# Hybrid network on eight cores: the Mamba scan's input product is made by ScalarE and TensorE instead of VectorE, and the instruction order is a new one

## The chip, the cores and the metric

One Trainium2 chip, eight NeuronCores. Each core computes one of eight sequences (512 tokens of 128 features), and no core speaks to another. The metric is device time in microseconds (us) of the slowest core; a profiled execution also gives its span, from the first to the last instruction of that core.

## The reference

The network is a chain of blocks: a bidirectional Mamba block, a mixture of eight experts, linear attention, the experts again, retention, a block of non-causal attention and experts, a causal attention, and the block of non-causal attention and experts again. Only the first block is touched by an edit of the computation's form. For each of the two directions it is

```python
delta = jax.nn.softplus(dt @ W_dt + b_dt)              # [T, Di], Di = 256
A = -jnp.exp(A_log)                                    # [Di, N], N = 16
dA = jnp.exp(delta[..., None] * A)
dBx = delta[..., None] * Bm[:, :, None, :] * xp[..., None]
def step(h, inp):
    dAt, dBxt, ct = inp
    h = dAt * h + dBxt
    return (h, jnp.einsum('bdn,bn->bd', h, ct))
```

`dt`, `Bm` and `Cm` are 64, 16 and 16 columns of one projection. So for each of the 16 states n there is a decay exp(delta·A_n), an input product (delta·xp)·B_n, a scan over the 512 tokens, a product with C_n, and a sum over n.

## The kernel before, in words

Each core runs two lanes. In the Mamba block lane 0 is the forward and lane 1 the backward direction; in the other blocks a lane is half of the tokens or heads. Each lane owns an SBUF `arena` and four PSUM banks; `product(s)` is the double bank made of banks 0 and 1 of lane s.

Channels lie on partitions: 256 channels are two halves side by side, so a [256 channels x 512 tokens] array is one tile of 128x1024. For lane s and state n, before the change:

- SyncE (`b_row`, `c_row`, L699 and L711) loads row n of B and row n of C from DRAM (`rows_dram`), broadcast to all partitions, 128x512 each.
- VectorE (`scan_v`, L761) multiplies `DX` = delta·xp by the B row and writes the product to PSUM; it needs the B row and, as the PSUM tile is single, the scan of n-1 (`state`).
- ScalarE (`scan_s`, L749) makes the decay with two Exp activations of 128x511, into a double buffer (it waits for the scan of n-2).
- VectorE (L768) scans the tile.
- GpSimd (`scan_p`, L775) multiplies the state by the C row, in place, in one of three buffers.
- TensorE (`sum_states`, L734) turns the result with eight transposing matmuls of 128x128 and accumulates them over n in banks 2 and 3, two states late.

`mamba_out` then copies the sum (L803), turns it back (L788) and projects it (L795). Ahead of the scans come `mamba_dir` (convolution, softplus; the last results are `delta` and `DX`, L674) and `gram` (products of the expert weights that use bank 1 of each lane; its end is `gram_ready`).

The order in which an engine takes the pieces of the flows is written out by hand in `TURNS`: a string of digits for each engine, one digit for each piece of a generator up to the next `yield`; 0 and 1 are the lanes' main flows, 2 and 3 their side flows (`gram`, routers). Within a flow the order is the program's. Every engine works its list strictly in order, so one that waits holds up all behind it. DMAs of the scan and of the later stacked loads (`stack_y`, `gather_stack` L1422) are all issued by SyncE's queue.

## Time and profile before

| | |
|---|---|
| time, median of 3 runs | 883.28 us (881.67 to 906.35) |
| the profiled execution | 881.19 us, span 879.4 us |
| spans of the eight cores | 874.7 to 879.4 us |
| PE busy | 579.1 us (66%) |
| DVE (VectorE) busy | 505.8 us (58%) |
| ACT (ScalarE) busy | 383.6 us (44%) |
| POOL (GpSimd) busy | 152.7 us (17%) |

Shares over the whole span mix stages with different limits. The part that matters runs from about 65 to 222 us. PE is TensorE's matmuls and PEld its weight loads, SPq the SyncE queue; the granted clock is TensorE's, 1.00 for 2.4 GHz and 0.50 for 1.2 GHz.

### The profile page before, as it was taken

The page shows a single profiled execution, that of the slowest core. Times are in us where ns is not written, and L with a number is a line of the kernel's source. Part 1 is how long each engine was busy: PE and PEld are TensorE (multiplying, and loading weights), DVE is VectorE, ACT ScalarE, POOL GpSimd, SP SyncE. Part 2 cuts the span into 40 slices and gives each one's busy share as a digit, 9 for nine tenths or more (in the row PEclk, how much of TensorE's full clock was granted, in tenths as well). Part 3 has the DMA queues.
Part 4 walks back from the last instruction along what each step waited for, and adds up shares of the span by engine and source line. Part 5 has one row for each costly group of instructions (what it writes and reads, how often), then busy time and mean ns, then how long its engine had stood idle before and what let it go on. Part 6 is the DMA issues. An engine that isn't in the chain of part 4 may idle for free.

```text
span 879.4 us, 9988 instructions; the slowest of 8 cores (874.7 to 879.4 us)
## 1 busy us (share of the span) xinstructions
PE 579.1 (66%) x3320; PEld 386.6 (44%) x3320; DVE 505.8 (58%) x1494; ACT 383.6 (44%) x707; POOL 152.7 (17%) x107
## 2 busy tenths in 40 slices
PE   5473434445789679836407787998077726787997
PEld 2252323334358537735304115996043323213896
DVE  3959999996767587854709205218192236504314
ACT  4573232321056116450217785653106535784752
POOL 1705666563000100210300000003000030000000
PEclk9765555556979689967759898998599857998999
DMA  9747444550000000041150000001300051000000
GB/s 278 278 76 119 109 131 101 124 105 5 0 1 1 1 0 1 13 109 48 30 147 4 2 1 1 1 1 47 114 9 2 1 120 60 3 1 1 1 1 13
DMA packets 30810, 45.33 MB, mean 52 GB/s; under 512 B 5080, under 2 KB 19816, under 8 KB 30376
## 3 DMA queue, kind: packets, MB, share of 16 engines
q1 hardware_dynamic: 29336, 32.66, 15.7%
q10 hardware_dynamic: 1424, 12.04, 4.2%
q8 instruction: 27, 0.44, 0.2%
q14 instruction: 23, 0.19, 0.1%
HBM read 37.07 MB, written 7.47 MB: 51 GB/s over the span
## 4 chain that ended last, share of the span: by engine, by line
PE 26%; DVE 12%; ACT 7%; DMA 6%; issue 2%; SPq 2%; POOL 0%; DVEq 0%; ACTq 0%
PE bank L1993 6%; PE bank L2006 6%; PE bank L1844 4%; DVE arena L1757 4%; ACT arena L1888 4%; PE bank L1821 3%; DVE arena L1720 2%; DMA parts<-arena 2%; SPq L1422 2%; DMA arena<-parts 2%; DMA arena<-diffs 2%; PE bank L1603 1%; PE bank L1739 1%; DVE small L431 1%; ACT arena L1748 1%
## 5 line engine op out<-in xcount | busy, mean ns | idle before, releaser
L449 POOL TENSOR_TENSOR small<-small,mhalf 128x2 f32<-128x2 f32 x30 | 21.2, 710 | 627.9 <-DVE small L436 627.7
L734 PE MATMUL bank<-consts,arena 128*128 128x128 f32 x256 | 62.9, 427 | 83.5 <-POOL arena L775 83.5
L775 POOL TENSOR_TENSOR arena<-arena 128x1024 f32<-128x1024 f32 x32 | 90.1, 2835 | 77.8 <-DVE arena L768 77.8
L734 PEld LDWEIGHTS bank<-consts,arena 128*128 128x128 f32 x256 | 50.3, 223 | 95.5 <-POOL arena L775 95.5
L1888 ACT ACTIVATE arena<-bank 128x1024 f32<-128x1024 f32 (+3 forms) x96 | 83.4, 920 | 17.9 <-PE bank L1821 11.2
L749 ACT ACTIVATE arena<-arena,weights 128x511 f32<-128x511 f32 x64 | 42.4, 713 | 88.6 <-DVE arena L768 88.5
L2022 ACT ACTIVATE arena<-bank,weights 128x256 f32<-128x256 f32 x128 | 56.4, 477 | 42.2 <-PE bank L1993 41.9
L1739 PE MATMUL bank<-arena 128*128 128x256 bf16 x256 | 39.7, 292 | 52.6 <-DMA arena<-diffs 42.8
L761 DVE TENSOR_TENSOR bank<-arena 128x1024 f32<-128x1024 f32 x32 | 73.0, 2321 | 0.0
L768 DVE TENSOR_TENSOR_SCAN arena<-arena,bank 128x1024 f32<-128x1024 f32 x32 | 71.3, 2265 | 0.1
L1757 DVE CUSTOM_DVE_ANT_0 arena<-bank,arena 128x256 f32<-128x256 f32 x128 | 46.2, 421 | 42.7 <-ACT arena L1748 42.3
L1993 PE MATMUL bank<-arena,weights 128*128 128x256 f32 x256 | 68.7, 400 | 2.4 <-ACT arena L2022 2.4
L1868 DVE RECIPROCAL arena<-bank 128x16 f32<-128x16 f32 x12 | 3.1, 256 | 111.6 <-PE bank L1853 111.6
L2006 PEld LDWEIGHTS bank<-weights,arena 128*128 128x128 f32 x512 | 64.8, 191 | 3.6 <-issue 1.0
L2006 PE MATMUL bank<-weights,arena 128*128 128x128 f32 x512 | 65.4, 274 | 0.7 <-DVE arena L2036 0.7
L1821 PE MATMUL bank<-arena 128*128 128x512 bf16 (+3 forms) x192 | 55.0, 375 | 14.5 <-ACT arena L1888 14.1
L2036 DVE SCALAR_TENSOR_TENSOR arena<-bank,arena 128x128 f32<-128x128 f32 x64 | 19.5, 347 | 71.1 <-PE bank L2006 71.1
L1748 ACT ACTIVATE arena<-bank 128x512 f32<-128x512 f32 x64 | 36.8, 597 | 48.0 <-PE bank L1739 45.3
L1739 PEld LDWEIGHTS bank<-arena 128*128 128x128 bf16 x256 | 22.1, 103 | 69.3 <-DMA arena<-diffs 43.2
L1993 PEld LDWEIGHTS bank<-arena,weights 128*128 128x128 f32 x256 | 46.6, 201 | 8.9 <-ACT arena L2022 4.2
L1844 PE MATMUL bank<-arena 128*9 128x512 f32 (+3 forms) x384 | 45.4, 550 | 0.0
L1154 ACT ACTIVATE arena<-arena,weights 128x256 f32<-128x256 f32 x64 | 35.2, 594 | 22.1 <-DVE arena L1165 21.9
(311 smaller groups left out, 1054.2 us busy)
## 6 DMA issues: line engine op xcount, KB each, us to landing
arena<-rows_dram SPq DMA_DIRECT2D x64, 256.0 KB, 5.4
weights<-in_wts ACTq DMA_DIRECT2D x1, 6612.0 KB, 33.6
parts<-arena SPq DMA_DIRECT2D x16, 384.0 KB, 4.2
arena<-parts SPq DMA_DIRECT2D x32, 192.0 KB
consts<-in_consts ACTq DMA_DIRECT2D x1, 1256.5 KB, 15.5
weights<-in_wts ACTq DMA_DIRECT2D x1, 1032.0 KB, 13.8
arena<-in_tables SPq DMA_DIRECT2D x8, 128.0 KB, 2.2
weights<-in_wts ACTq DMA_DIRECT2D x1, 960.0 KB, 10.3
```

What stands on the lines that cost most here:

```text
L734: last = pe.matmul(bank(s, 2 + t // 2)[:, at:at + P], BX(s, n)[:, h, t * P:(t + 1) * P], I, is_transpose=True, start=n == 0 and t % 2 == 0 ...
L761: v.tensor_tensor(halves(product(s)[:, :]), halves(ar(s, DX, 1024)), BB(s, n).unsqueeze(1).to_broadcast([P, 2, T]), ALU.mult).then_inc(c.r ...
L768: v.tensor_tensor_scan(ar(s, RING + 2048 + 1024 * (n % 3), 1024), ar(s, RING + 1024 * (n % 2), 1024), product(s)[:, :], 0.0, ALU.mult, ALU ...
L775: g.tensor_tensor(BX(s, n), BX(s, n), CB(s, n).unsqueeze(1).to_broadcast([P, 2, T]), ALU.mult).then_inc(c.raises("state_c"), 1)
L1739: last = pe.matmul(to.rearrange("p (l t) -> p l t", l=LANES) if half else to, q_stack(s, par)[:, a2, qt * P:(qt + 1) * P], keys, start=Tru ...
L1757: last = v.tensor_tensor_reduce(risen(s, k)[:, par, :], bank(s, 2 * k + par)[:, TD:T], risen(s, k)[:, par, :], 1.0, -3.0e38, ALU.add, ALU. ...
L1821: last = pe.matmul(bank(s, par)[:, 0:T - q0], k_stack(s)[:, a2, kt * P:(kt + 1) * P], q_stack(s, par)[:, a2, q0:T], start=True, stop=not c ...
L1844: last = pe.matmul(bank(s, b)[32 * k:32 * k + HD + 1, q0:T], vaug(of)[:, tile, s * LANE_HEADS + 4 * q + k, :], quad_probs(s, kt, k // 2, T ...
L1888: a.activation(quad_probs(s, kt, two, n), both_banks(s, 0, n), ACT.Exp, scale=SCORE_SCALE).then_inc(c.drains(1), 1)
L1993: pe.matmul(lane_bank(s, j % 2), w("We1", e * H1 + j * P, P), ar(s, OT1, TL), start=True, stop=True).then_inc(c.fills(j % 2), 1)
L2006: last = pe.matmul(bank(s, 2)[:, t * P:(t + 1) * P], h1(s, e, j)[:, t * P:(t + 1) * P], w("We2", (e * 4 + j) * P, P), start=j == 0, stop=j ...
L2022: a.activation(h1(s, e, j), lane_bank(s, j % 2), ACT.Gelu, bias=w("be1", e * 4 + j, 1)).then_inc(c.drains(j % 2), 1)
```

## The change

The B row is no longer broadcast over partitions. `mamba_dir` turns the B and C rows (four transposes of 32 rows) and `DX` (eight transposes) once for each lane, and ScalarE copies them to SBUF: tokens are then on partitions. For each state ScalarE scales the four turned 128x256 tiles by column n of the turned B, a scalar for each partition, and TensorE turns the result back with eight transposes straight into `product(s)`. VectorE keeps the scans. The B rows' DMAs are gone; the C rows are still broadcast. The turned tiles lie where `DX` and old B rows were, and `SCALED` gives two buffers of four tiles.

```diff
-        BB = lambda s, n: ar(s, (DX + 1024, RING + 6144)[n % 2], 512)
+        BT = DX + 1280
+        SCALED = ((0, 256, 512, 768), (RING + 6144, RING + 6400, RING + 6656, DX + 1024))
+        rows_turned = lambda s: ar(s, BT, NT * 2 * NS).rearrange("p (t k) -> p t k", t=NT)
+        dx_turned = lambda s, t: ar(s, DX + DI * t, DI)
+        scaled = lambda s, n, t: ar(s, SCALED[n % 2][t], DI)
...
+            yield
+            c.wait_free(0, 2)
+            for t in range(NT):
+                last = pe.matmul(bank(s, 0)[:, t * 2 * NS:(t + 1) * 2 * NS], ar(s, DTT + t * P, P)[RK:RK + 2 * NS, :],
+                                 I[RK:RK + 2 * NS, RK:RK + 2 * NS], is_transpose=True, start=True, stop=True)
+            last.then_inc(c.fills(0), 1)
+            for k in range(2):
+                yield
+                pe.wait_ge(c.sem("delta"), c.nth("delta"))
+                c.wait_free(2 + k, 2)
+                for t in (2 * k, 2 * k + 1):
+                    for h in range(2):
+                        at = (t % 2) * DI + h * P
+                        last = pe.matmul(bank(s, 2 + k)[:, at:at + P], ar(s, DX + h * T + t * P, P), I, is_transpose=True,
+                                         start=True, stop=True)
+                last.then_inc(c.fills(2 + k), 1)
...
+            a.copy(ar(s, BT, NT * 2 * NS), bank(s, 0)[:, 0:NT * 2 * NS]).then_inc(c.drains(0), 1)
...
+                a.copy(ar(s, DX + 2 * DI * k, 2 * DI), bank(s, 2 + k)[:, :]).then_inc(c.drains(2 + k), 1)
...
-        def b_row(c, s, n):
...
+        def scan_t(c, s, n):
+            yield
+            pe.wait_ge(c.sem("scaled"), c.nth("scaled"))
             if n == 0:
...
+                pe.wait_ge(c.sem("gram_ready"), c.past("gram_ready"))
...
+            else:
+                pe.wait_ge(c.sem("state"), c.past("state"))
+            for t in range(NT):
+                for h in range(2):
+                    last = pe.matmul(product(s)[:, h * T + t * P:h * T + (t + 1) * P], scaled(s, n, t)[:, h * P:(h + 1) * P], I,
+                                     is_transpose=True, start=True, stop=True)
+            last.then_inc(c.raises("product"), 1)
             if n >= LAG:
                 yield from sum_states(c, s, n - LAG, LAG)
...
+            if n >= 2:
+                yield
+                a.wait_ge(c.sem("product"), c.past("product", 1))
+            for t in range(NT):
+                last = a.activation(scaled(s, n, t), dx_turned(s, t), ACT.Identity, scale=rows_turned(s)[:, t, n:n + 1])
+            last.then_inc(c.raises("scaled"), 1)
...
-            v.tensor_tensor(halves(product(s)[:, :]), halves(ar(s, DX, 1024)),
-                            BB(s, n).unsqueeze(1).to_broadcast([P, 2, T]), ALU.mult).then_inc(c.raises("product"), 1)
```

All six strings of `TURNS` are new, for the whole network and not only for the scans. One line as an example:

```diff
-        "0101310120101010101010101010101010101010101011000111100010100100011110100101",
+        "0101201031000101010110110100101101001101101000110100011101010100011110100101",
```

In the rows below `arena0` and `bank00` are lane 0's arena and first double bank, `arena1` and `bank10` lane 1's; the bracket holds the semaphores for which a row waits.

ScalarE at the start of the scans, before (lane 1's decays of n = 0 and 1 stand 22 rows further up, so here lane 0's come first):

```order
L639 ACT_TABLE_LOAD [waits gate_0]
L639 ACTIVATE arena0<-arena0 128x1024 [waits one_plus_0]
L883 COPY context<-bank00 128x256 [waits grammed_0,w1_turned_0]
L886 ACTIVATE G<-bank10 128x128 [waits grammed_1]
L887 ACTIVATE weights<-bank10 128x1
L886 ACTIVATE G<-bank00 128x128 [waits grammed_0]
L887 ACTIVATE weights<-bank00 128x1
L749 ACT_TABLE_LOAD
L749 ACTIVATE arena0<-arena0,weights 128x511 [waits delta_0]
L749 ACTIVATE arena0<-arena0,weights 128x511 x3
L749 ACTIVATE arena1<-arena1,weights 128x511 [waits state_1]
```

and in the changed kernel, from the same Ln of the second lane on (L659 is the old L639, L781 the scaling, L787 the old L749, L662 and L667 the copies of turned rows and turned `DX`):

```order
L659 ACTIVATE arena1<-arena1 128x1024 [waits one_plus_1]
L914 COPY ret_rows<-bank10 128x256 [waits grammed_1,w1_turned_1]
L781 ACTIVATE arena0<-arena0 128x256 [waits drained3_0,filled0_0,drained2_0,filled0_1,drained0_0,delta_0]
L781 ACTIVATE arena0<-arena0 128x256 x3
L787 ACT_TABLE_LOAD
L787 ACTIVATE arena0<-arena0,weights 128x511 x2
L781 ACTIVATE arena0<-arena0 128x256 x4
L787 ACTIVATE arena0<-arena0,weights 128x511 x2
L662 COPY arena1<-bank10 128x128 [waits filled0_1]
L667 COPY arena1<-bank11 128x512 [waits filled3_1,filled2_1]
L917 ACTIVATE G<-bank10 128x128 [waits grammed_1]
L918 ACTIVATE weights<-bank10 128x1
```

Lane 0 now leads, the decays come one state at a time, and each is paired with four scalings.

TensorE inside the scans, before: groups of eight transposes that wait for GpSimd alone.

```order
L734 MATMUL bank11<-consts,arena1 128x128 x7
L734 MATMUL bank01<-consts,arena0 128x128 [waits state_c_0]
L734 MATMUL bank01<-consts,arena0 128x128 x7
L734 MATMUL bank11<-consts,arena1 128x128 [waits state_c_1]
L734 MATMUL bank11<-consts,arena1 128x128 x7
```

and in the changed kernel, where L746 turns scaled tiles into the product and L762 is the old L734:

```order
L746 MATMUL bank00<-consts,arena0 128x128 [waits state_0,scaled_0]
L746 MATMUL bank00<-consts,arena0 128x128 x7
L746 MATMUL bank10<-consts,arena1 128x128 [waits state_1,scaled_1]
L746 MATMUL bank10<-consts,arena1 128x128 x7
L762 MATMUL bank11<-consts,arena1 128x128 [waits state_c_1]
L762 MATMUL bank11<-consts,arena1 128x128 x7
L762 MATMUL bank01<-consts,arena0 128x128 [waits state_c_0]
L762 MATMUL bank01<-consts,arena0 128x128 x7
```

Each group of the sum now stands behind a group that waits for a scan and a scaling.

SyncE's queue at the stacked loads of the first non-causal attention, before:

```order
L1422 DMA arena1<-parts0 48x1x2048 [waits ones_1,q_out_1,q_out_0]
L1422 DMA arena1<-parts0 48x1x2048
L1422 DMA arena0<-parts0 48x1x2048 [waits ones_0,q_out_1,q_out_0]
L1422 DMA arena0<-parts0 48x1x2048
L1422 DMA arena1<-parts1 48x1x2048 [waits ones_1,k_out_1,k_out_0]
L1422 DMA arena1<-parts1 48x1x2048
L1422 DMA arena1<-diffs 48x1x1024 [waits ones_1,diff_out_1,diff_out_0]
L1422 DMA arena1<-diffs 48x1x1024
```

and in the changed kernel (L1453 is the old L1422):

```order
L1453 DMA arena0<-parts0 48x1x2048 [waits ones_0,q_out_1,q_out_0]
L1453 DMA arena0<-parts0 48x1x2048
L1453 DMA arena0<-parts1 48x1x2048 [waits ones_0,k_out_1,k_out_0]
L1453 DMA arena0<-parts1 48x1x2048
L1453 DMA arena0<-diffs 48x1x1024 [waits ones_0,diff_out_1,diff_out_0]
L1453 DMA arena0<-diffs 48x1x1024
L1453 DMA arena1<-parts0 48x1x2048 [waits ones_1,q_out_1,q_out_0]
```

The lane whose scores TensorE makes first has all its loads behind six issues instead of eight here; in the retention and in the causal attention it is four instead of six, and in the second non-causal attention six instead of eight again.

## Rows read from the trace of the kernel before

**Rows 1.** Windows: us, then PE, PEld, DVE, ACT, POOL busy (count), clock, DMA, GB/s

```profile
110.00:132.00 22.00, 8.14 (x34) 6.41 (x34) 22.00 (x11) 7.06 (x11) 13.80 (x6) 0.50 0.49 130
```

**Rows 2.** Source lines of the scan: count, then ns min/median/max; groups: busy, mean

```profile
L749 ACT ACTIVATE arena<-arena,weights x64: 704/707/724, 51.9 to 193.0; 128x511 f32<-128x511 f32 x64
L775 POOL TENSOR_TENSOR arena<-arena x32: 2342/2794/3335, 68.9 to 207.3; 128x1024 f32<-128x1024 f32 x32
...
L761 DVE TENSOR_TENSOR bank<-arena 128x1024 f32<-128x1024 f32 x32 | 73.0, 2321 | 0.0
L768 DVE TENSOR_TENSOR_SCAN arena<-arena,bank 128x1024 f32<-128x1024 f32 x32 | 71.3, 2265 | 0.1
```

**Rows 3.** Timeline, one period of both lanes: start, us, engine, line, count

```profile
181.08 4.45 DVE L768 TENSOR_TENSOR_SCAN arena<-arena,bank 128x1024 f32<-128x1024 f32 x2
...
183.43 5.64 POOL L775 TENSOR_TENSOR arena<-arena 128x1024 f32<-128x1024 f32 x2 [3.36 <-DVE arena L768]
185.45 4.71 DVE L761 TENSOR_TENSOR bank<-arena 128x1024 f32<-128x1024 f32 x2
...
185.84 1.97 PE L734 MATMUL bank<-consts,arena 128*128 128x128 f32 x8 [3.74 <-POOL arena L775]
```

**Rows 4.** ScalarE activations of other lengths: source lines, and timeline

```profile
L1154 ACT ACTIVATE arena<-arena,weights x64: 584/600/602, 249.0 to 365.4; 128x256 f32<-128x256 f32 x64
...
L609 ACT ACTIVATE arena<-arena,weights x4: 802/804/806, 17.8 to 23.3; 128x512 f32<-128x512 f32 x4
...
65.34 2.56 ACT L749 ACTIVATE arena<-arena,weights 128x511 f32<-128x511 f32 x4
...
332.84 1.09 ACT L1154 ACTIVATE arena<-arena,weights 128x256 f32<-128x256 f32 x2 [0.58 <-DVE arena L1165]
```

**Rows 5.** Timeline, the stretch ahead of the scans

```profile
50.60 1.28 ACT L749 ACT_TABLE_LOAD   x1
51.89 2.55 ACT L749 ACTIVATE arena<-arena,weights 128x511 f32<-128x511 f32 x4
...
60.28 1.06 ACT L639 ACTIVATE arena<-arena 128x1024 f32<-128x1024 f32 x1
...
65.30 1.22 DVE L761 TENSOR_TENSOR bank<-arena 128x1024 f32<-128x1024 f32 x1
```

**Rows 6.** Timeline, the end of the scans and mamba_out

```profile
204.90 2.29 DVE L768 TENSOR_TENSOR_SCAN arena<-arena,bank 128x1024 f32<-128x1024 f32 x1
...
209.12 0.59 ACT L803 COPY arena<-bank 128x512 f32<-128x512 f32 x1 [0.27 <-PE bank L734]
...
209.85 1.94 PE L788 MATMUL bank<-consts,arena 128*128 128x128 f32 x8 [0.77 <-ACT arena L803]
211.58 1.91 PE L734 MATMUL bank<-consts,arena 128*128 128x128 f32 x8
213.89 2.16 PE L795 MATMUL bank<-arena,weights 128*128 128x512 f32 x4 [0.39 <-DVE arena L815]
215.89 1.04 PE L788 MATMUL bank<-consts,arena 128*128 128x128 f32 x8
```

**Rows 7.** The granted clock: windows, and the matmuls ahead of a rise

```profile
45.99 3.70 PE L588 MATMUL bank<-arena,weights 128*96 128x512 f32 x4 [0.76 <-issue]
...
48.00:51.00 3.00, 3.00 (x7) 1.24 (x7) 2.09 (x4) 1.26 (x3) 0.00 (x0) 0.59 0.01 3
...
214.25:214.50 0.25, 0.25 (x1) 0.11 (x1) 0.00 (x0) 0.00 (x0) 0.00 (x0) 0.93 0.00 0
```

**Rows 8.** Stacked loads: pieces of the chain, and who waited for whom

```profile
392.28 0.70 SPq L1422
...
393.03 8.60 DMA arena<-parts
...
PE bank L1739 <- DMA arena<-diffs: 42.8, 2, 21.7
...
404.21 1.14 PEld L1579 LDWEIGHTS bank<-arena 128*64 128x64 f32 x6 [0.30 <-DMA arena<-parts]
```

More of the change, by code:

```diff
@@ L99 @@
                   "softplus_part": 3, "one_plus": 1, "delta": 1,
-                  "rows_out": 16, "bank0": 2, "bank1": 1, "bank2": 2, "bank3": 2},
-    "scan_start": {"decay_ready": 1, "product": 1, "state": 1, "state_c": 1, "b_row0": 16, "b_row1": 16, "c_row0": 16},
-    "scan_second": {"decay_ready": 1, "product": 1, "state": 1, "state_c": 1, "b_row0": 16, "c_row1": 16},
-    "scan_even": {"decay_ready": 1, "product": 1, "state": 1, "state_c": 1, "summed": 1, "b_row1": 16, "c_row0": 16},
-    "scan_odd": {"decay_ready": 1, "product": 1, "state": 1, "state_c": 1, "summed": 1, "b_row0": 16, "c_row1": 16},
-    "scan_end": {"decay_ready": 1, "product": 1, "state": 1, "state_c": 1, "summed": 1, "c_row1": 16},
+                  "rows_out": 16, "bank0": 3, "bank1": 1, "bank2": 3, "bank3": 3},
+    "scan_start": {"decay_ready": 1, "product": 1, "state": 1, "state_c": 1, "scaled": 1, "c_row0": 16},
+    "scan_second": {"decay_ready": 1, "product": 1, "state": 1, "state_c": 1, "scaled": 1, "c_row1": 16},
+    "scan_even": {"decay_ready": 1, "product": 1, "state": 1, "state_c": 1, "summed": 1, "scaled": 1, "c_row0": 16},
+    "scan_odd": {"decay_ready": 1, "product": 1, "state": 1, "state_c": 1, "summed": 1, "scaled": 1, "c_row1": 16},
+    "scan_end": {"decay_ready": 1, "product": 1, "state": 1, "state_c": 1, "summed": 1, "scaled": 1, "c_row1": 16},
     "mamba_out": {"summed": 1, "gated": 1, "bank0": 1, "bank2": 2, "bank3": 2},
@@ L639, in mamba_dir_s @@
             a.activation(ar(s, LW, 1024), ar(s, W1P, 1024), ACT.Ln).then_inc(c.raises("softplus_part"), 1)
+            yield
+            a.wait_ge(c.filled(0), c.fill(0, 2))
+            a.copy(ar(s, BT, NT * 2 * NS), bank(s, 0)[:, 0:NT * 2 * NS]).then_inc(c.drains(0), 1)
+            for k in range(2):
+                yield
+                for b in (2, 3):
+                    a.wait_ge(c.filled(b), c.fill(b, 2))
+                a.copy(ar(s, DX + 2 * DI * k, 2 * DI), bank(s, 2 + k)[:, :]).then_inc(c.drains(2 + k), 1)
         def mamba_dir_v(c, s, arg):
@@ L695, in b_row @@
                 nc.sync.wait_ge(c.sem("rows_out"), c.past("rows_out"))
-            if n >= 2:
-                yield
-                nc.sync.wait_ge(c.sem("product"), c.past("product"))
-            nc.sync.dma_start(BB(s, n), rows_dram[s][0, n:n + 1, :].to_broadcast([P, T])).then_inc(c.raises(f"b_row{n % 2}", 16), 16)
-        def c_row(c, s, n):
-            if n == 0:
-                yield
                 nc.sync.wait_ge(c.filled(3), c.fill_past(3))
@@ L713, in scan_y @@
         def scan_y(c, s, n):
-            if n == 0:
-                yield from b_row(c, s, 0)
-            if n < NS - 1:
-                yield from b_row(c, s, n + 1)
             yield from c_row(c, s, n)
         def scan_t(c, s, n):
+            yield
+            pe.wait_ge(c.sem("scaled"), c.nth("scaled"))
+            if n == 0:
+                pe.wait_ge(c.sem("gram_ready"), c.past("gram_ready"))
+                for b in (0, 1):
+                    pe.wait_ge(c.drained(b), c.fill_past(b))
+            else:
[5 more added lines that the diff above has]
+            last.then_inc(c.raises("product"), 1)
             if n >= LAG:
@@ L744, in scan_s @@
                 a.wait_ge(c.sem("delta"), c.past("delta"))
+                for b in (0, 2, 3):
+                    a.wait_ge(c.drained(b), c.fill_past(b))
+                for k in c.lanes():
+                    a.wait_ge(k.filled(0), k.fill_past(0, RAISES["mamba_dir"]["bank0"]))
+            if n >= 2:
+                yield
+                a.wait_ge(c.sem("product"), c.past("product", 1))
+            for t in range(NT):
+                last = a.activation(scaled(s, n, t), dx_turned(s, t), ACT.Identity, scale=rows_turned(s)[:, t, n:n + 1])
+            last.then_inc(c.raises("scaled"), 1)
             if n >= 2:
```

54 lines of the change are left out of this document (25 added, 29 removed).

## The prediction

> **What bounds the kernel now.** I read the windows of the scan stage first. In a stretch of 22 us VectorE is busy for all 22.00, GpSimd for 13.8, TensorE for 8.1 at a granted clock of 0.50, ScalarE for 7.1 [rows 1]. The groups of lines say why: 32 products at L761 cost 73.0 us (mean 2321 ns), 32 scans at L768 71.3 us (mean 2265 ns), with an idle time of 0.0 and 0.1 us before them [rows 2]. The timeline shows one period of both lanes: two scans in 4.45, two products in 4.71, and again, 9.0 us a period [rows 3]. From the first product at 65.30 [rows 5] to the end of the last scan at 204.90 + 2.29 = 207.19 [rows 6] this is 141.9 us, and nothing but VectorE's own work sets it. The products are dear because GpSimd runs beside them: the first product, alone, took 1.22 [rows 5], a pair beside GpSimd 4.71. GpSimd in turn takes 2.34 us beside a scan (the minimum of L775, and in rows 3 the first sum at 185.84 begins 2.41 us after GpSimd's start at 183.43) and up to 3.3 beside products [rows 2, 3].
>
> **The change, part by part.** Each price is for one lane and one state, 32 of them in all.
>
> VectorE loses the products, 73.0 us of 144.3. It keeps 71.3: 2.25 a scan, 4.5 a period of both lanes.
>
> ScalarE keeps two decays. Four of them back to back took 2.56 and one takes 0.707, so the pitch is (2.56 - 0.707) / 3 = 0.617 [rows 2, 4]. It gains four scalings of 128x256, a form the trace lacks. Nearest are the decays, of the same kind with one scalar operand but 511 long. The price of length is seen where two operands are used: 0.804 for 512, 0.600 for 256 [rows 4], so 0.204 less. That makes 0.617 - 0.204 = 0.413 a scaling. The upper end is L1154 as it stands, with two operands and another function: its pairs have a pitch of 1.09 - 0.60 = 0.49 [rows 4]; the lower, if all of a decay's pitch went with its length, is 0.617 x 256 / 511 = 0.31. I take 0.413, as the operands match and rows show how little goes with length. Sum: 4 x 0.413 + 2 x 0.617 = 2.89 us, 5.8 a period, 92.3 in all. The Trainium skill ("ScalarE: Activation LUTs", What ACT_TABLE_LOAD costs) prices an activation at 186 ns plus 0.833 ns an element, 93 ns more for each pointer operand, and lets neighbours overlap by 93 ns; an estimate from that page is 399 ns a scaling, 51 us for the 128 against 53 by rows and 63 by the pitch of L1154.
>
> TensorE keeps its eight transposes for the sum and gains eight for the product. Eight took 1.97 at clock 0.50 [rows 3] and 1.04 at clock 1.00 [rows 6]. A period holds four groups: 7.3 us cold (16 in a row took 213.49 - 209.85 = 3.64 [rows 6], 1.82 a group), 4.2 warm. ScalarE's 5.8 lies between the two.
>
> GpSimd beside scans alone: 2 x 2.34 = 4.7 a period. SyncE loses 32 of 64 broadcasts; the C rows had no wait and have the queue for themselves.
>
> So **ScalarE becomes the bound**, if TensorE gets its full clock in most of the stretch. The buffers allow it: scaled tiles and decays have two, and a lane's own circle (scan 2.25, turning back 1.97 cold, two handovers of under 0.1) is 4.4 us, under 5.8. I walked the new order for the first 13 scalings with these prices and clock 0.50, and ScalarE never had to wait; TensorE's backlog begins only some 20 us into the scans.
>
> When the stream starts: before, the second lane's Ln ended at 60.28 + 1.06 = 61.34 [rows 5]. Ahead of it stood a table load and four decays, 1.28 + 2.55 = 3.8 us [rows 5]; in the new order these come after. In their place come one more table load for Exp (1.28), the two copies of the turned `DX` (0.59 each, as L803 [rows 6]), and two small copies that I put at 0.3 each. 61.3 - 3.8 + 1.3 + 1.2 + 0.6 = 60.6. From there: one table load 1.3, lane 1's copies and the last piece of `gram` 1.9, the 92.3: ScalarE ends at 156.1 if it never waits. Behind its last decay two scans remain, 4.5: 160.6. For waits I add 5 (nothing at the lower end; TensorE's cold price at the upper, below): the last scan ends near 165.6, against 207.19. **Gain 41.6.**
>
> The tail (last GpSimd product, sum, copy, turning back, projection) holds two groups of eight that cost 1.82 cold and 1.04 warm: **gain 1.6**, if the clock is up already. Cover gone: the copies of turned `DX` (1.2) and the first scalings (1.65) now lie between `delta` and the first scan; they are in the 60.6.
>
> The new order elsewhere. I can price one thing. TensorE stands before the stacked loads for 42.8 us in the two non-causal stages [rows 8], and in the retention the chain runs through six issues, the last of 0.70 at 392.28, and then 8.60 us of landing [rows 8]. The new queue puts the first lane's loads two issues earlier in all four such stages: 2 x 0.70 = 1.4 us each, **gain 5.6** in all. The second lane's loads stay last; TensorE was held 0.30 us for them in the retention [rows 8] and has more of the first lane's rows before them now. If the landing shrinks as well, 2.5 us a stage: the sixth issue's landed at 401.63, the eighth's by 404.2 [rows 8], 1.3 us an issue. Lower end 0, upper 10. The rest of the new order, some 600 us of stages with the same work, I put at nothing, with 8 us to either side.
>
> Sum against the profiled execution's 881.2 (0.2% under the median of 883.3): 881.2 - 41.6 - 1.6 - 5.6 = 832.4. With the 0.2%: **834 us**, 5.6% less.
>
> **The clock, weighed.** The sum needs TensorE above 0.50. In the scans it never rose, with 8.1 of 22 us busy [rows 1]. Back-to-back transposes ran from 209.85 to 213.49, ordinary matmuls from 213.89, and the clock was up within 214.25 to 214.50 [rows 6, 7]: 4.4 us after the transposes began, 0.4 after the ordinary ones. With ordinary matmuls from 45.99 on, the window 48 to 51 has a mean of 0.59, so the rise was near 50.5: 4.5 us after the start [rows 7]. So the transposes look as good as ordinary work, but no row shows a rise without any of the latter, nor a stretch held up by transposes alone. The Trainium skill ("TensorE: Matmul & The Clock Gate", Part 4: PE-mode transpose) says that the full clock does not engage for transposes, as they do not count as busy in the same way. By that rule the first rival holds.
>
> **The rivals.**
> - *TensorE stays at half clock and becomes the bound*. About 57 of its 64 groups remain when its backlog begins near 80 us. At 1.82 each that ends at 184, at 1.97 plus 0.1 for each handover at 198; before, the last sum ended at 213.5. Gain 15.5 to 29.5 and the 5.6, against 883.3: 848 to 862. For it: no row with transposes alone at 1.00. Against it: the equal 4.4 and 4.5 us. Chance 0.15, with its two ends 845 to 864. This is what the page's rule would give.
> - *ScalarE's scaling costs 0.49 or 0.31*: 128 x 0.077 = 9.9 us more, 844; at 0.31 it is 128 x 0.10 = 13 us less, 821. Both are inside the forecast's own range.
> - *No change that counts*: in-order waits. Each of ScalarE's 32 turns waits for a product of two states ago, TensorE's groups wait in one list for scans, scalings and GpSimd. If each turn loses 1.0 us on average, 32 us are lost, 27 more than I took up: 861; within 2% of before from 1.2 us a turn on. Against it: the walk without a wait. Chance 0.07, some of it for losses in the new order of the other stages.
> - *Slower*: the lanes fall into one circle, and scaling 1.65, turning 1.97, scan 2.25 and decays 1.23 follow each other instead of overlapping: 7.1 us a turn, 32 x 7.1 = 227 us from 60.6, so 288 where I forecast 165.6: 956. It makes the kernel 2% slower from (207.2 + 7.2 + 17.6 - 60.6) / 32 = 5.4 us a turn on, against 2.9 of ScalarE's own work. Two lanes and two buffers speak against it. Chance 0.03.
>
> **How the numbers follow.** The forecast, ScalarE as the bound, 820 to 844: chance 0.75. Its range holds 0 to 10 for the loads, 0.31 to 0.49 for a scaling, no waits to twice mine, and the unpriced order. The range that should hold 8 in 10 reaches up into the first rival: 820 to 856. Runs of this kernel can tell about 2% from no change, that is 866 to 901. Faster 0.90 (0.75 + 0.15), same 0.07, slower 0.03.
>
> **What would show it.** Right: a period of 5.8 to 6.1 us on ScalarE with hardly any idle time before the scalings; the pitch of a scaling near 0.41; the scans still at 2.25 with gaps before them, GpSimd at 2.34; TensorE's clock near 1.00 from about 90 us on; the last scan's end at 162 to 168; 1.5 to 2.5 us less waiting before each stacked stage. Wrong: a clock of 0.50 through the scans with TensorE busy without a gap (then ScalarE waits for `product`); a pitch of 0.49; GpSimd slower beside scans than the 2.34 taken from rows where it overlapped them; or a last scan as forecast and a span that is not, which would put the loss into the new order of the other stages.

## The result, and the profile after

| | before | after |
|---|---|---|
| time, lowest to highest | 881.7 to 884.4 us | 834.4 to 837.7 us |
| ratio, 95% interval | | 0.947 (0.943 to 0.951) |
| the profiled execution | 881.19 us, span 879.4 | 834.41 us, span 832.6 |
| end of the last scan, slowest core | 207.2 us | 167.3 us |
| the same, median of the eight cores | 208.0 us | 163.7 us |

The kernel is 5.3% faster; 834 was forecast, with 820 to 856. (Executions in which the cores of a die ran at a lower clock, two of the five of the new kernel, are left out of the times and ratios here and below.) Of 46.8 us of span, 39.9 lie ahead of the last scan's end.

The windows of the scan stage after, slowest core (columns as in [rows 1]):

```profile
core 3 of [0, 1, 2, 3, 4, 5, 6, 7], span 832.6 us
66.00:88.00 22.00, 14.61 (x76) 13.04 (x77) 13.84 (x11) 21.94 (x46) 7.37 (x4) 0.64 0.23 76
88.00:110.00 22.00, 14.96 (x95) 14.15 (x94) 15.31 (x7) 22.00 (x48) 16.12 (x7) 0.77 0.25 78
110.00:132.00 22.00, 15.95 (x136) 14.46 (x135) 18.71 (x10) 22.00 (x47) 19.06 (x9) 1.00 0.31 94
132.00:154.00 22.00, 15.63 (x123) 14.56 (x122) 17.16 (x8) 22.00 (x48) 18.73 (x9) 0.92 0.36 96
```

Read the fourth busy time first: it was 7.1 in [rows 1] and is now 22.00 of 22, while VectorE's (the third) fell from 22.00 to between 13.8 and 18.7. The last number but two is TensorE's granted clock, 0.50 before, now 0.64 in the first stretch and 0.77 to 1.00 in the others. The page's groups:

```profile
L806 POOL TENSOR_TENSOR arena<-arena 128x1024 f32<-128x1024 f32 x32 | 74.9, 2365 | 54.4 <-DVE arena L799 54.4
L799 DVE TENSOR_TENSOR_SCAN arena<-arena,bank 128x1024 f32<-128x1024 f32 x32 | 71.5, 2274 | 23.3 <-PE bank L746 15.8
L746 PE MATMUL bank<-consts,arena 128*128 128x128 f32 x256 | 39.6, 309 | 26.4 <-DVE arena L799 23.8
L781 ACT ACTIVATE arena<-arena 128x256 f32<-128x256 f32 x128 | 53.5, 496 | 0.0
```

The scan (L799) costs what it did in [rows 2], and now has 23.3 us of idle time before it. The scaling (L781) has 0.0: ScalarE never waits. GpSimd's product (L806) lost its slow cases: a mean of 2365 ns with no VectorE product beside it. How long one scaling takes is read off a run of eight, and one decay off a run of four:

```profile
start us, us, engine line op out<-in xcount [idle before <-releaser]
79.93 3.30 ACT L781 ACTIVATE arena<-arena 128x256 f32<-128x256 f32 x8
83.13 1.33 ACT L787 ACTIVATE arena<-arena,weights 128x511 f32<-128x511 f32 x2
84.35 1.70 ACT L781 ACTIVATE arena<-arena 128x256 f32<-128x256 f32 x4
85.96 2.55 ACT L787 ACTIVATE arena<-arena,weights 128x511 f32<-128x511 f32 x4
```

From 79.93 to 83.13, where the decays begin, eight scalings fit: 0.400 each (neighbours overlap, so 496 ns in the group is not the pitch). The decays have (2.55 - 0.71) / 3 = 0.61. A state is 4 x 0.40 + 2 x 0.61 = 2.83 us.

One view contradicts this. The chain of waits from 60 to 175 us names GpSimd:

```profile
by line: POOL arena L806 52.4%; issue 28.6%; DVE arena L799 4.0%; PE bank L762 2.7%; ACT arena L781 1.4%; ACT arena L787 1.2%; DVE arena L841 1.2%; ACT L655 1.1%; ACT L787 1.1%; PE bank L746 0.9%; ACT arena L652 0.9%; ACT arena L659 0.9%; P
```

So "GpSimd bounds the scans" had to be taken as a rival.

### The profile page after: what moved, and what is told of

Its sections match the earlier page's. It is cut to its first block, busy times and chain, and to the rows that moved or that the text cites. A ratio compares the mean times of both kernels' runs of the same rounds, so it can differ in the third digit from the quotient of the medians.

```text
span 832.6 us, 10637 instructions; the slowest of 8 cores (824.0 to 832.6 us)
## 1 busy us (share of the span) xinstructions
PE 603.8 (73%) x3600; PEld 410.7 (49%) x3600; DVE 435.3 (52%) x1462; ACT 435.8 (52%) x841; POOL 136.4 (16%) x107
## 4 chain that ended last, share of the span: by engine, by line
PE 46%; DVE 20%; ACT 10%; POOL 8%; issue 8%; DMA 6%; SPq 2%; ACTq 0%; DVEq 0%; POOLq 0%
POOL arena L806 7%; PE bank L2037 7%; PE bank L2024 6%; PE bank L1875 5%; PE bank L1160 4%; PE bank L1852 4%; DVE arena L1788 4%; ACT arena L1919 3%; PE bank L1170 3%; DVE arena L1751 2%; DMA parts<-arena 2%; DMA arena<-parts 2%; DMA arena<-diffs 2%; PE bank L1770 2%; SPq L1453 1%
## 5 line engine op out<-in xcount | busy, mean ns | idle before, releaser
L1919 ACT ACTIVATE arena<-bank 128x1024 f32<-128x1024 f32 (+3 forms) x96 | 83.3, 919 | 18.6 <-PE bank L1852 12.1
L806 POOL TENSOR_TENSOR arena<-arena 128x1024 f32<-128x1024 f32 x32 | 74.9, 2365 | 54.4 <-DVE arena L799 54.4
L799 DVE TENSOR_TENSOR_SCAN arena<-arena,bank 128x1024 f32<-128x1024 f32 x32 | 71.5, 2274 | 23.3 <-PE bank L746 15.8
L1770 PE MATMUL bank<-arena 128*128 128x256 bf16 x256 | 41.4, 302 | 44.7 <-DMA arena<-diffs 33.8
L746 PE MATMUL bank<-consts,arena 128*128 128x128 f32 x256 | 39.6, 309 | 26.4 <-DVE arena L799 23.8
L2067 DVE SCALAR_TENSOR_TENSOR arena<-bank,arena 128x128 f32<-128x128 f32 x64 | 19.5, 346 | 74.9 <-PE bank L2037 74.8
L781 ACT ACTIVATE arena<-arena 128x256 f32<-128x256 f32 x128 | 53.5, 496 | 0.0
L1770 PEld LDWEIGHTS bank<-arena 128*128 128x128 bf16 x256 | 22.5, 105 | 62.8 <-DMA arena<-diffs 34.2
L746 PEld LDWEIGHTS bank<-consts,arena 128*128 128x128 f32 x256 | 33.6, 162 | 31.2 <-ACT arena L781 21.4
L1852 PEld LDWEIGHTS bank<-arena 128*128 128x128 bf16 x192 | 14.3, 98 | 66.7 <-ACT arena L1919 48.8
## 6 DMA issues: line engine op xcount, KB each, us to landing
weights<-in_wts ACTq DMA_DIRECT2D x1, 1032.0 KB, 13.8
```

Source lines behind the costliest of these rows:

```text
L746: last = pe.matmul(product(s)[:, h * T + t * P:h * T + (t + 1) * P], scaled(s, n, t)[:, h * P:(h + 1) * P], I, is_transpose=True, start=Tr ...
L781: last = a.activation(scaled(s, n, t), dx_turned(s, t), ACT.Identity, scale=rows_turned(s)[:, t, n:n + 1])
L799: v.tensor_tensor_scan(ar(s, RING + 2048 + 1024 * (n % 3), 1024), ar(s, RING + 1024 * (n % 2), 1024), product(s)[:, :], 0.0, ALU.mult, ALU ...
L806: g.tensor_tensor(BX(s, n), BX(s, n), CB(s, n).unsqueeze(1).to_broadcast([P, 2, T]), ALU.mult).then_inc(c.raises("state_c"), 1)
L1770: last = pe.matmul(to.rearrange("p (l t) -> p l t", l=LANES) if half else to, q_stack(s, par)[:, a2, qt * P:(qt + 1) * P], keys, start=Tru ...
L1852: last = pe.matmul(bank(s, par)[:, 0:T - q0], k_stack(s)[:, a2, kt * P:(kt + 1) * P], q_stack(s, par)[:, a2, q0:T], start=True, stop=not c ...
```

## Who sets the pace of the scans

The measure is the stretch from ScalarE's first scaling to the end of the last scan, read on all eight cores. In the changed kernel it is 98.4 to 99.3 us. It is free of what happens ahead of it and behind it.

**GpSimd halved.**

```diff
-            g.tensor_tensor(BX(s, n), BX(s, n), CB(s, n).unsqueeze(1).to_broadcast([P, 2, T]), ALU.mult)
+            g.tensor_tensor(BX(s, n)[:, 0:1], BX(s, n)[:, 0:1], CB(s, n).unsqueeze(1), ALU.mult)
```

> The changed kernel, but GpSimd multiplies only the first half of each state's columns by its C row; the second half is left unmultiplied, so part of the computation is left out. The chain of waits of the changed kernel runs through GpSimd for more of the scan stage than through any other engine. If GpSimd sets the pace there, its 32 products of 2.37 us become about 1.2 us, and the scans get up to 30 us shorter or as much as the next bound allows. If ScalarE sets it: the scans end where they did within 1 us, and only the last product and sum behind them get 1.2 us shorter; span 830 to 832.

Stretch: 98.4 to 99.3 us, the very numbers of the changed kernel. Two windows (slowest core) show GpSimd, the fifth busy time, at 8.9 and 11.2 of 22, ScalarE at 22.00 as ever:

```profile
core 1 of [0, 1, 2, 3, 4, 5, 6, 7], span 848.1 us
88.00:110.00 22.00, 15.61 (x106) 14.66 (x104) 15.72 (x8) 22.00 (x48) 8.91 (x7) 0.83 0.45 85
110.00:132.00 22.00, 16.06 (x137) 14.80 (x138) 17.95 (x9) 22.00 (x47) 11.20 (x9) 1.00 0.42 96
```

The rival falls. The chain had stepped from one GpSimd product to the next and called the gaps "issue". As halving GpSimd changed nothing, it had followed an engine that was waiting and not the one waited for; the 28.6% of "issue" in it can be read as a sign of that. The whole time (843 us at best) is above the 830 to 832 I expected; as the stretch is unchanged, that lies behind the scans, and I did not follow it further than to the cores' mean clock, 0.81 to 0.85 here against 0.84 to 0.86.

**ScalarE made dearer.**

```diff
             for t in range(NT):
-                last = a.activation(scaled(s, n, t), dx_turned(s, t), ACT.Identity, scale=rows_turned(s)[:, t, n:n + 1])
+                for lo, hi in ((0, DI),) if t < 2 else ((0, P), (P, DI)):
+                    last = a.activation(scaled(s, n, t)[:, lo:hi], dx_turned(s, t)[:, lo:hi], ACT.Identity, scale=rows_turned(s)[:, t, n:n + 1])
```

> The changed kernel, but the third and fourth scaling of each state are made as two of 128 columns each instead of one of 256: the same work in 64 more instructions of ScalarE. From the first scaling to the end of the last scan the changed kernel takes 98.4 to 99.3 us on its eight cores. A decay of 511 columns has a pitch of 0.62, a scaling of 256 one of 0.40, so a column costs 0.85 ns and an instruction 0.18 us whatever its length: 64 x 0.18 = 11.7 us. If ScalarE sets the pace in the order as it stands: 109 to 112 us. If the handovers between VectorE and TensorE do, which the first run (one tile moved to VectorE, stretch 99.6 to 102.3 us, no gain) speaks for: under 103, since ScalarE's idle time would take most of it up.

Stretch: 109.9 to 111.2 us, 11 to 12 us more for 11.7 of work added (the kernel took 845.4 us, one execution). ScalarE's time counts in full. One such slope settles a bound better than any busy share.

**ScalarE made cheaper: a tile to VectorE.** The first attempt at a better kernel.

```diff
-            for t in range(NT):
+            for t in range(NT - 1):
                 last = a.activation(scaled(s, n, t), ...
...
         def scan_v(c, s, n):
...
+            if n < NS - 2:
+                scale_v(c, s, n + 2)     # v.tensor_scalar(scaled(s, n, 3), dx_turned(s, 3), rows_turned(s)[:, 3, n:n + 1], None, ALU.mult)
```

> The changed kernel, but of the four scaled tiles of each state VectorE makes the last one, right behind the scan of two states before; ScalarE makes three. The order of all pieces is untouched. If ScalarE sets the pace of the scans (its eight scalings and four decays fill 5.84 us of a period): it loses 32 x 0.40 = 12.8 us, and the scans end 12.8 us earlier. VectorE gains 32 tiles of 128x256, which I put at 0.25 us each, so it stands at 2 x (2.27 + 0.25) = 5.04 us a period, as long as ScalarE's 5.84 - 0.80 = 5.04; where the two wait for each other up to 5 us of the gain are lost. Span 8 to 13 us shorter than that of the changed kernel, some 820 to 826. If GpSimd or TensorE's chain of turnings sets the pace: no change, 832. If VectorE does: 8 us longer.

Stretch: 99.6 to 102.3 us, ratio 0.953 (0.947 to 0.960), 838.9 us at best. No gain at all where I expected 8 to 13 us. "No change" had been put down only for GpSimd or TensorE as the bound, and that is not what the two runs above show. ScalarE was no longer full (18.0 to 20.7 of 22), so it no longer set the pace, and yet the pace stayed. VectorE's timeline (slowest core) shows one reason:

```profile
core 5 of [0, 1, 2, 3, 4, 5, 6, 7], span 837.1 us
108.77 2.29 DVE L811 TENSOR_TENSOR_SCAN arena<-arena,bank 128x1024 f32<-128x1024 f32 x1 [1.00 <-PE bank L748]
110.97 0.33 DVE L795 TENSOR_SCALAR arena<-arena 128x256 f32<-128x256 f32 x1
111.78 2.29 DVE L811 TENSOR_TENSOR_SCAN arena<-arena,bank 128x1024 f32<-128x1024 f32 x1 [0.48 <-PE bank L748]
...
116.42 0.33 DVE L795 TENSOR_SCALAR arena<-arena 128x256 f32<-128x256 f32 x1
117.75 2.29 DVE L811 TENSOR_TENSOR_SCAN arena<-arena,bank 128x1024 f32<-128x1024 f32 x1 [1.00 <-PE bank L748]
```

Where one lane has two scans in a row, the second waits 1.00 us for TensorE (L748, the turning back): there is one `product(s)` buffer, so it can be filled only behind the first scan. And ScalarE, in order too, waited up to 2.3 us for products and up to 1.1 for scans. The new order gives one lane two scans in a row seven times from the fourth scan on (the expectation of the run with the lanes alternated says eleven; I had counted wrongly), which costs little as long as ScalarE is slower still. To tell this from the cost of VectorE's 32 new instructions, two runs each changed one thing.

**ScalarE made cheaper, nobody dearer.**

```diff
-            for t in range(NT):
+            for t in range(NT if n < 2 else NT - 1):
                 last = a.activation(scaled(s, n, t), ...
```

> The changed kernel, but from the third state of each lane on ScalarE leaves out the fourth scaling, so the last quarter of those input products is taken from an old tile: part of the computation is left out, and no other engine gets anything to do instead. ScalarE loses 28 x 0.40 = 11.3 us. If ScalarE alone holds the stretch of 99 us: 87 to 89. If a second bound lies right beneath it, in the order in which lanes follow each other on VectorE and TensorE (a scan and the turning behind it take 2.27 + 1.06 + two handovers, 3.5 us, whenever one lane has two scans in a row): 95 to 99. In the second case the first run failed for the order and not for VectorE's 32 more instructions.

Stretch: 91.8 to 95.2 us, median 93.5 (the kernel took 833.6 us, one execution): half of the 11.3 us arrived, so my two alternatives were both too sharp. A second bound lies some 5 us beneath the first.

**The lanes alternated, nobody cheaper.** What stood on VectorE, and what now (lane and state; GpSimd, TensorE and ScalarE accordingly):

```diff
-0:3 1:1 0:4 1:2 0:5 1:3 1:4 0:6 1:5 1:6 0:7 1:7 0:8 0:9 1:8 0:10 ...
+0:3 1:1 0:4 1:2 0:5 1:3 0:6 1:4 0:7 1:5 0:8 1:6 0:9 1:7 0:10 1:8 ...
```

> The changed kernel with another order of the pieces of the scans alone: from the fourth scan on the lanes alternate strictly on every engine (lane 0 three states ahead), where the order as it stands gives one lane two scans in a row eleven times. If ScalarE sets the pace as long as it has all its work: the stretch stays at 98 to 101 us (up to 2 us more at the end, where lane 1's last three states stand alone). If handovers within a lane set it: 94 or less.

Stretch: 96.9 to 97.3 us, 2 us less in the median, a little under what I gave for ScalarE as the bound (the kernel took 832.7 us, one execution). The stream itself is as long as ever: both start at 68.7 us on the slowest core, and the last scaling begins at 160.1 where it was 160.3. Nearly all of the gain comes behind it, at the last scans. From the 17th scan to the 25th 22.6 us pass, 2.83 a scan, ScalarE's own price.

**Both.**

> One scaled tile of four on VectorE, as in the first run, and the strictly alternating order. ScalarE then has 5.04 us of work a period, VectorE 2 x (2.29 + 0.20) = 4.98, TensorE 4.2 at full clock, GpSimd 4.73. If the first run had no gain because of one lane's scans in a row: the stretch falls from 99 to 87 to 91 us and the kernel to 824 to 832. If the gain is not there because VectorE waits for the handover from TensorE whatever the order, or because its new instructions stand in the way: 98 to 102 again, and 840.

Ratio 0.943 (0.939 to 0.946), 828.2 to 832.9 us. The windows (slowest core):

```profile
core 5 of [0, 1, 2, 3, 4, 5, 6, 7], span 827.4 us
88.00:110.00 22.00, 17.55 (x145) 15.67 (x144) 22.00 (x19) 22.00 (x46) 21.56 (x10) 0.99 0.34 98
110.00:132.00 22.00, 17.48 (x147) 15.60 (x146) 22.00 (x19) 22.00 (x46) 21.57 (x10) 1.00 0.36 108
```

VectorE and ScalarE are both full, GpSimd to 21.6: eight scans take 19.5 us, 2.44 each. With the tile on VectorE, the order alone is worth 6 us of stretch (medians: 100.6 to 94.6). But the order is not the whole of why the first tile gained nothing: the run in which nobody took the tile over had the same order and a stretch of 93.5, so VectorE's own scalings cost 7 us there. Its scans follow each other every 2.44 us instead of every 2.18 to 2.20 wherever no wait stands between them, and one of its scalings is slow, as follows.

The stretch with both edits was 91.3 us on two cores only, and 94.3 to 95.0 on six. Most of that is one instruction. One after the other, VectorE's early scalings on a good core and on the slowest:

```profile
core 0 of [0, 1, 2, 3, 4, 5, 6, 7], span 823.3 us
79.58 0.85 DVE L795 TENSOR_SCALAR arena<-arena 128x256 f32<-128x256 f32 x3
80.54 2.37 POOL L820 TENSOR_TENSOR arena<-arena 128x1024 f32<-128x1024 f32 x1 [2.82 <-DMA arena<-rows_dram]
```

```profile
core 5 of [0, 1, 2, 3, 4, 5, 6, 7], span 827.4 us
79.94 2.96 DVE L795 TENSOR_SCALAR arena<-arena 128x256 f32<-128x256 f32 x3
80.10 2.38 POOL L820 TENSOR_TENSOR arena<-arena 128x1024 f32<-128x1024 f32 x1 [2.02 <-DVE arena L811]
```

Three scalings end in 0.85 us where GpSimd begins after them, and in 2.96 where it begins beside them. The source line on core 5 names the odd one:

```profile
L795 DVE TENSOR_SCALAR arena<-arena x32: 325/327/2450, 67.4 to 150.0; 128x256 f32<-128x256 f32 x32
```

It delays the fourth scan by 2.1 us. The rest of the 3.0 to 3.7 us is TensorE at half clock: on the six cores a turning back that takes 1.94 us instead of 1.06 delays the last scans but one by 0.6 to 0.9, and on four of them another delays the second scan by 0.9. In the first attempt, with the order as it was, all eight cores have the long scaling; there it is on the slowest core

```profile
core 5 of [0, 1, 2, 3, 4, 5, 6, 7], span 837.1 us
L795 DVE TENSOR_SCALAR arena<-arena x32: 326/328/2444, 72.4 to 159.7; 128x256 f32<-128x256 f32 x32
```

## The stretch ahead of the scans

The first scaling started at 68.70 us on the profiled core, where I had forecast 60.6. The timeline of ScalarE and TensorE after, slowest core:

```profile
47.78 0.17 ACT L918 ACTIVATE weights<-bank 128x1 f32<-128x1 f32 x1
49.32 0.28 ACT L917 ACTIVATE G<-bank 128x128 f32<-128x128 f32 x1 [1.37 <-PE bank L941]
49.49 0.17 ACT L918 ACTIVATE weights<-bank 128x1 f32<-128x1 f32 x1
49.54 1.06 ACT L641 ACTIVATE arena<-arena 128x1024 f32<-128x1024 f32 x1
...
56.39 0.58 ACT L644 COPY arena<-bank 96x512 f32<-96x512 f32 x1 [2.77 <-PE bank L592]
```

```profile
52.64 3.71 PE L592 MATMUL bank<-arena,weights 128*96 128x512 f32 x4
56.14 0.63 PE L933 MATMUL bank<-consts,weights 128*128 128x128 f32 x2
57.02 3.78 PE L600 MATMUL bank<-arena,weights 64*128 64x512 f32 x4 [0.24 <-ACT arena L644]
```

Lane 1's tanh (L641) could have run at 43.2, when VectorE had ended the convolution; in the new order it stands behind two copies of `gram` that wait for TensorE. Then its `W_x` and `W_dt` matmuls (L592, L600) take 3.7 us each, at half clock. In [rows 7] the first of them was cold too, but then the clock rose, and `W_dt` of the kernel before shows what that is worth, 2.24 us in all:

```profile
50.47 1.12 PE L596 MATMUL bank<-arena,weights 64*128 64x512 f32 x2
...
52.51 1.12 PE L596 MATMUL bank<-arena,weights 64*128 64x512 f32 x2
```

The two causes can be told apart over the cores, which do the same work at different clocks. Core 3 and core 0 of this execution, with the clock behind the busy times:

```profile
core 3: us, PE busy (x) PEld busy (x) DVE busy (x) ACT busy (x) POOL busy (x), PEclk, DMA share, GB/s
44.00:66.00 22.00, 20.86 (x69) 13.67 (x68) 7.87 (x12) 14.43 (x27) 0.00 (x0) 0.50 0.03 9
core 0: us, PE busy (x) PEld busy (x) DVE busy (x) ACT busy (x) POOL busy (x), PEclk, DMA share, GB/s
44.00:66.00 22.00, 15.36 (x66) 10.41 (x66) 11.46 (x17) 17.73 (x33) 0.00 (x0) 0.72 0.10 28
```

Core 3 (clock 0.50) started at 68.7, core 1 (0.50) at 67.8, cores 0, 2 and 7 (0.72) at 63.3 to 63.4, core 5 (0.68) at 61.3; cores 4 and 6 (0.66, 0.73) lie between, at 67.0 and 66.2, so the mean over the window is not all of it. The median is 64.8. Of the 8.1 us missed on the slowest core 4.2 are there in the median too; the rest goes with that core's colder TensorE.

**Another order ahead of the scans.** ScalarE's part of the edit, by pieces (g0, g1: `gram` of lane 0 and 1; L641 is lane 1's tanh, L644 its copy):

```diff
-L648 L648 g1 L652 g0 L655 g1 g0 L641 g1 L659 g1 L662 L644 ...
+L648 L641 L648 g1 L652 g0 L655 L659 L644 g1 L662 ...
```

> The changed kernel with another order of the pieces ahead of the scans alone: the second lane's conv tanh on ScalarE, its product with 1 on VectorE and its W_x matmuls on TensorE stand ahead of gram's pieces instead of behind them, and what follows from them too. No work is added or removed. If the late start of ScalarE's stream (68.7 us where I had forecast 60.6) comes from this order: the first scaling starts at 62 to 65 us and the scans end 3 to 6 us earlier, span 826 to 830. If it comes from TensorE, which has 20.9 us of work in the 22 us from 44 to 66 us at half clock, then the same work ends no earlier: the second lane's scans wait for gram and the end of the scans stays within 1 us of 167.3.

The first scaling starts at 61.5 to 62.8 us on all eight cores, clock 0.64 to 0.77 in the window from 44 to 66 on every one of them. The last scan ended at 161.8 to 164.1, against 160.6 to 167.3: better by 3.2 on the worst core, by 0.2 in the median (163.5). From the first scan to the ninth 30.9 us pass in the median where it had been 28.3: the second lane waits for `gram`, whose matmuls had been moved behind. Ratio 0.951 (0.948 to 0.953), 837.9 to 840.4 us: no faster than the changed kernel, where I had expected 826 to 830. The late start does come from the order (which also moved the clock, so the two are not separated), and the second reading holds for the end: by the ninth scan most of the head start is taken back.

**This head with the tile on VectorE, order as it was.**

> The two edits together: VectorE makes one tile of four, and the order ahead of the scans is the new one. If both reasons hold the gains add up, since one shortens the pitch of the scans and the other moves their start: 11 to 18 us under the changed kernel, 815 to 822. If the second only moves a wait to the start of the second lane's scans, it is worth no more than the first alone.

838.3 us at best, and a stretch of 99.6 to 101.7: no gain over either part, where 815 to 822 had been expected if the gains added up. The order of the lanes and the long scaling (on all eight cores) are both still in it.

## The other 600 us

Behind the scans the traces show what I had priced at 5.6 us. TensorE's idle time before the matmuls of the two non-causal stages, by the page's groups after, then in the run that puts the old order back behind the scans:

```profile
L1770 PE MATMUL bank<-arena 128*128 128x256 bf16 x256 | 41.4, 302 | 44.7 <-DMA arena<-diffs 33.8
```

```profile
L1770 PE MATMUL bank<-arena 128*128 128x256 bf16 x256 | 40.7, 301 | 49.7 <-DMA arena<-diffs 40.0
```

33.8 us against 42.8 in [rows 8], and 40.0 with the old order: a good part of the wait was the order of the loads.

**The old order there, the new scans.** The numbers of the order are cut where the mix of the lanes ends; ahead of the cut they are the changed kernel's, behind it those of before (`TURNS` of the five engines).

> The changed kernel, but from the stage behind the scans and the mix of the lanes on, every engine follows the order that the kernel before has there: the scans and their new order stay, the new order of the other 600 us goes. I forecast 5.6 us for the loads of the stacked stages and nothing, 8 to either side, for the rest; the traces show the end 5.4 us nearer to the end of the scans (medians of the cores). If the new order gave that: 5 to 7 us slower than the changed kernel, 840 to 844. If it came with the warmer clock or by chance: the same 837.

**The new order there, the old scans.**

> The other half: the kernel before, with the products of the scans on VectorE and its own order up to the end of that stage, and the new order of every engine behind it. The same two readings: 4 to 7 us faster than before (0.5 to 0.8%), 877 to 879, if the new order is worth that by itself; 883 if not.

The first has the ratio 0.949 (0.945 to 0.953) against 0.947 of the changed kernel: 1.6 us, with an interval of some 5 to either side. (In the one execution traced of each, the cores need 668 us in the median behind their last scan there and 664 in the changed kernel, so 4 us are not excluded.) The second has 1.002 (1.000 to 1.005): 2 us slower than before, not 4 to 7 faster. It has all that was won at the loads: from SyncE's first issue of a stage to TensorE's first matmul, in medians of the cores, before 12.6, 13.4, 12.0 and 13.9 us for the four stages, here 10.0, 11.3, 9.9 and 11.2, 9.5 less in all. But TensorE then takes longer over what it began sooner: 3.0 us in the retention, from its first matmul on the loaded rows to its last, and 1.9 and 3.1 in the first passes of the two non-causal stages (L1770's matmuls in the changed kernel). That is 8.0 of the 9.5, and the kernel gains nothing. The first lane begins sooner, the second lane's loads come as late as ever; that this is why the passes take longer is my reading and was not tried by itself.

**The loads alone.**

```diff
-        "1010100010101011011010010110100110100110011000111000111010101001111001010110001000111010101",
+        "1010100010101011011010010110100110100110101000111101100010101001101011010110001101100010101",
```

> The changed kernel, but in the four stages with stacked loads SyncE issues the loads of both lanes alternately again, as before, instead of the first lane's ahead of the second's. Nothing else moves. By my forecast the first lane's matmuls start 1.4 us later in each of the four stages and the kernel gets 5.6 us longer, 843; the traces of before and after show 2.5 to 4.6 us less waiting in each stage but stages that last 2 to 3 us longer, by which the waits come back and the end moves by 0 to 3 us: 837 to 840.

Ratio 0.971 (0.968 to 0.974), 20 us slower than the changed kernel, far outside both readings. The same group there:

```profile
L1770 PE MATMUL bank<-arena 128*128 128x256 bf16 x256 | 41.7, 303 | 61.4 <-DMA arena<-diffs 50.9
```

The wait at the start of the four stages is 12.1, 18.4, 14.7 and 17.9 us, 22 more in all than the 41.2 of the changed kernel. Copying the order of before (in the non-causal stages the second lane's queries first) is no undoing here: before, the second lane led those stages on every engine, in the changed kernel the first does, and TensorE stands at the head of its queue for rows that now come last. A load that comes later than the order of the engines wants it costs its full delay; one that comes sooner is worth nothing if the next load isn't sooner too.

## The version the runs point to

Tile on VectorE from the third state on, alternating lanes, and the other order ahead of the scans (the "third run" of the expectation). Without VectorE's scalings of the first two states the place of the long one is gone; in the trace no scaling of this version takes more than 0.53 us.

> The version the runs point to: VectorE makes one scaled tile of four from the third state on (the first two states stay with ScalarE), the lanes alternate, and the order ahead of the scans is that of the third run. With the tiles on VectorE and the alternating order the stretch was 91 to 95 us; in six of its eight cores one of VectorE's early scalings lasted 2.45 us instead of 0.33 while GpSimd ran, which this version leaves no place for. The other order ahead starts ScalarE at 62 us on every core, against 61 to 69. If both hold: last scan at 152 to 157 and 820 to 826 us, against 831. If the second lane's late gram takes the head start back, as in the third run: the end of the scans at 158 to 160 and 829 to 832.

826.6 to 829.3 us, ratio 0.938 (0.936 to 0.940): 0.9% under the changed kernel, the intervals do not touch. The first scaling starts at 62.0 and the last scan ends at 155.3 us (medians of the cores), as expected if both parts held; the time lies just above the 820 to 826 of that reading. Its windows, slowest core:

```profile
core 4 of [0, 1, 2, 3, 4, 5, 6, 7], span 825.3 us
88.00:110.00 22.00, 17.48 (x147) 15.61 (x146) 22.00 (x19) 22.00 (x47) 21.59 (x10) 1.00 0.64 104
110.00:132.00 22.00, 17.48 (x147) 15.60 (x145) 22.00 (x19) 22.00 (x46) 21.60 (x10) 1.00 0.67 108
132.00:154.00 22.00, 16.12 (x125) 14.50 (x124) 19.36 (x14) 16.13 (x33) 20.24 (x9) 0.92 0.57 86
```

From the ninth scan on, eight of them take 19.5 us. The first eight still take 28.3: there `gram` and lane 1's start bound it, as I read the order, which is the next thing to work on. Against the changed kernel the last scan ends 8.4 us sooner in the medians, and the ratio's 0.9% is 8 us.

## Why the prediction was right, and where it was not

| step | forecast | measured |
|---|---|---|
| ScalarE is the bound, TensorE warm | 0.75 | so: 22.00 of 22, clock 0.77 to 1.00 from 88 us on; 11 us for 11.7 added |
| pitch of a scaling, a decay | 0.413, 0.617 | 0.400, 0.61 |
| first scaling | 60.6 us | 68.7 (cores: 61.3 to 68.7, median 64.8) |
| ScalarE's stream from there | 95.5 | 93.3 (68.7 to 162.0) |
| waits in it | 5 | 0 |
| behind the last decay | 4.5 | 5.3 |
| end of the last scan | 165.6 us | 167.3, median 163.7 |
| tail | 1.6 gained | 0.4 gained |
| stacked loads | 5.6 gained | about 11 of waiting gone, end of the kernel within the interval of none |

- The mechanism held, and the price from unlike rows too: taking off a length term seen elsewhere (0.204 for 256 columns) gave 0.413 where a simple ratio gave 0.31.
- The step "when the stream starts" failed. It took the old order's 61.34 for lane 1's Ln, and subtracted and added instructions behind it; but ahead of it the new order had moved lane 1's tanh behind `gram`, and TensorE was at half clock there on the slowest core. The sum came out by luck, because the allowance for waits (5) and the stream (2.2) were too dear by nearly as much: 8.1 late, 7.2 early, 0.8 late is the 1.7 between 165.6 and 167.3. The range of the head should have been its own term.
- The step on the stacked loads had the direction of the wait right, and half its size; it failed in taking a wait at a stage's start for time of the kernel. The runs show both directions: 9.5 us less waiting on the kernel before gave no gain. That 6.9 us of the slowest core's span are gone behind the last scan, against 1.6 + 5.6 in the sum, is therefore no confirmation: neither term was found at its size, and where the 6.9 come from stays open.
- The rival "TensorE stays at half clock", 0.15, is out: the window from 110 to 132 us holds the two transposing lines alone (L746 and L762, 136 matmuls), at a granted clock of 1.00. The Trainium skill ("TensorE: Matmul & The Clock Gate", Part 4: PE-mode transpose) says that the full clock does not engage for transposes. This case's trace does not agree with it, and the measurement decides; the 4.4 and 4.5 us of [rows 6, 7] were the better guide. The clock was not near 1.00 from 90 us on, as the forecast had it: on the slowest core it was 0.77 from 88 to 110, and 0.50 between 94 and 98. ScalarE did not wait even so.
- The rival "in-order waits" did not hold for the change as made, with no wait on ScalarE. It held one step on: with the first tile on VectorE ScalarE did wait, and nothing was gained. The stretch was 6 us shorter once the lanes alternated, and 7 shorter in the order as it was when VectorE was spared the scalings.

## What to carry to other kernels

When an engine that waits for nothing carries the stage, add a known amount of work to it and see whether the stage grows by that amount; neither the chain of waits (52% on an engine whose halving changed nothing) nor a busy share says it as surely. A hand-written order fits one set of prices: after making the bound engine cheaper, look for places where one lane has two turns in a row with a single buffer between engines, and look at what the instructions that were moved cost on the engine that takes them, before judging the edit. And a wait that shrinks at the start of a stage is no gain until the last of the stage's loads is sooner too.

## What the runs showed of the hardware

- A VectorE scaling of 128x256 in SBUF (TENSOR_SCALAR, float32) that begins while a GpSimd product runs ends 0.15 us behind that product, or later: begun 0.08 us into it, it lasts 2.44 to 2.45 us (six cores with both edits, all eight in the first attempt); begun 0.34 us ahead of its end, 0.49; begun 0.11 ahead, the usual 0.33. In the two windows of the run with both edits GpSimd is busy for 21.6 of 22 us and the scalings still take 0.33, as they begin that late in a product. The scans beside GpSimd show nothing of the kind: 2.28 us with GpSimd busy for 21.6 of 22. The cases differ in the instruction and in an operand from PSUM; which of the two matters was not tried.
- GpSimd's product takes 2.34 to 2.41 us in the changed kernel, where scans run beside it, and up to 3.3 beside VectorE's products of an SBUF operand pair in [rows 2, 3].
- In one execution the cores run the same stretch (44 to 66 us) at mean clocks from 0.50 to 0.73, and start the scalings up to 7.4 us apart; the two cores at 0.50 are the latest. Another order ahead made it 0.64 to 0.77, and 61.5 to 62.8 us, on all.
- The broadcast of a row lands in 3.1 us (median) now that only the C rows are left; before, B and C rows together, it was 5.4.
